# Graph network and expert layer: x loads behind the destination list, and a routing loop with float32 one-hots and one number

## What was changed

In the first stage the 492 filling elements of the destination list are issued first, and ScalarE waits for the whole destination list before it issues its loads of x. In the routing, partition and window become one number, entry = 128 * (number + 1) + partition, where number counts windows from 0 to 195 over both choices. ScalarE scales the one-hot of the chunk (204 columns) by it, into float32, and the one-hot of the place is written in float32, so that one float32 matmul per choice replaces two in bfloat16.

```diff
@@ -261,6 +261,9 @@
         def _(block):
             @block.sync
             def _(sp):
+                if LAST < GE:
+                    before = dst[(NG - 1) * GE - (GE - LAST):(NG - 1) * GE].rearrange("(a e) -> a e", a=1)
+                    sp.dma_start(raw_d[GT - 1:GT, NT - 1, LAST:GE], before).then_inc(loaded_d, 16)
                 for raw, x, got in ((raw_d, dst, loaded_d), (raw_s, src, loaded_s)):
                     if raw is raw_s:
                         sp.wait_ge(filled, 1)
@@ -270,10 +273,6 @@
                             sp.dma_start(raw[0:full, t, :], rows(x, t, full)).then_inc(got, 16)
                     tail = x[(NG - 1) * GE:E].rearrange("(a e) -> a e", a=1)
                     sp.dma_start(raw[GT - 1:GT, NT - 1, 0:LAST], tail).then_inc(got, 16)
-
-                if LAST < GE:
-                    before = dst[(NG - 1) * GE - (GE - LAST):(NG - 1) * GE].rearrange("(a e) -> a e", a=1)
-                    sp.dma_start(raw_d[GT - 1:GT, NT - 1, LAST:GE], before).then_inc(loaded_d, 16)
                 sp.wait_ge(rows_ready, 1)
                 for t in range(NT):
                     sp.dma_start(mod_rows[t * GT:(t + 1) * GT, :], b_mod[:, t, :]).then_inc(stored, 16)
@@ -285,6 +284,7 @@
             @block.scalar
             def _(act):
                 act.wait_ge(cleared, 1)
+                act.wait_ge(loaded_d, 16 * (NT - (GT == 1) + 1 + (LAST < GE)))
                 for b in range(K["late_x"], S.NB):
                     load_x(act, K, S, x, b)
 
@@ -1886,15 +1886,15 @@
         slot_f, slot_i = T.sb("slot_f", [P, NW, 2]), T.sb("slot_i", [P, NW, 2], I32)
         chunk_i, place_i = T.sb("chunk_i", [P, NW, 2], I32), T.sb("place_i", [P, NW, 2], I32)
         chunk, place = T.sb("chunk", [P, NW, 2]), T.sb("place", [P, NW, 2])
-        hot = T.sb("hot", [P, RING, 2, P], BF16)
-        hot_p = T.sb("hot_p", [P, RING, 2, P], BF16)
-        hot_w = T.sb("hot_w", [P, RING, 2, P], BF16)
+        hot = T.sb("hot", [P, RING, 2, P])
         hot_c = T.sb("hot_c", [P, RING, 2, NS], BF16)
+        hot_v = T.sb("hot_v", [P, RING, 2, NS])
+        entry = T.sb("entry", [P, NW, 2])
         block_f, row_f, gap, gap_row, second, token_f = [
             T.sb(n, [P, NS]) for n in "block_f row_f gap gap_row second token_f".split()]
         ps_own = [T.ps(f"own{i}") for i in range(2)]
         ps_pre = [T.ps(f"pre{i}") for i in range(2)]
-        ps_p, ps_w = T.ps("p"), T.ps("w")
+        ps_v = T.ps("v")
 
         def half(v, i):
             return v[:, i * HALF:(i + 1) * HALF, :]
@@ -1935,10 +1935,9 @@
 
                     w = RING * i + b
                     act.wait_ge(matched, w + 1)
-                    act.activation(hot_p[:, b, :, :], hot[:, b, :, :], ACT.Copy, scale=K["part"][:, 0:1])
                     for n in range(2):
-                        ins = act.activation(hot_w[:, b, n, :], hot[:, b, n, :], ACT.Copy,
-                                             scale=num[:, one(w + (NW * n + 1))])
+                        ins = act.activation(hot_v[:, b, n, :], hot_c[:, b, n, :], ACT.Copy,
+                                             scale=at1(entry, w)[:, n:n + 1])
                     ins.then_inc(built, 1)
                 pace(act, NW, [(scales, 0)], RING)
 
@@ -1963,19 +1962,16 @@
                 for i in range(2):
                     mm = pe.matmul(ps_pre[i][:, 0:HALF * EX], tri[:, :], half(both, i), start=True, stop=True)
                 mm.then_inc(sums_in, 1)
-                for ps in (ps_p, ps_w):
-                    pe.matmul(ps[:, 0:NS], K["zeros"][:, 0:P], K["zeros"][:, 0:NS], start=True, stop=False)
+                pe.matmul(ps_v[:, 0:NS], K["zeros"][:, 0:P], K["zeros"][:, 0:NS], start=True, stop=False)
 
                 def places(i, b):
                     pe.wait_ge(built, RING * i + b + 1)
                     for n in range(2):
-                        pe.matmul(ps_p[:, 0:NS], hot_p[:, b, n, :], hot_c[:, b, n, :], start=False, stop=False)
-                        mm = pe.matmul(ps_w[:, 0:NS], hot_w[:, b, n, :], hot_c[:, b, n, :], start=False, stop=False)
+                        mm = pe.matmul(ps_v[:, 0:NS], hot[:, b, n, :], hot_v[:, b, n, :], start=False, stop=False)
                     mm.then_inc(used, 1)
                 pace(pe, NW, [(places, 0)], RING)
-                for ps in (ps_p, ps_w):
-                    mm = pe.matmul(ps[:, 0:NS], K["zeros"][:, 0:P], K["zeros"][:, 0:NS], start=False, stop=True)
-                mm.then_inc(token_in, 1)
+                pe.matmul(ps_v[:, 0:NS], K["zeros"][:, 0:P], K["zeros"][:, 0:NS], start=False, stop=True
+                          ).then_inc(token_in, 1)
 
             @block.vector
             def _(dve):
@@ -1985,7 +1981,13 @@
                 dve.tensor_tensor(both[:, :, :], hots[0][:, :, :], hots[1][:, :, :], ALU.add).then_inc(both_in, 1)
                 dve.wait_ge(counted, 1)
                 dve.tensor_copy(num[:, :], num_i[:, :])
-                dve.tensor_copy(num_b[:, :], num_i[:, :])
+                ins = dve.tensor_copy(num_b[:, :], num_i[:, :])
+                link(ins)
+                for n in range(2):
+                    ins = dve.tensor_scalar(entry[:, :, n], num[:, NW * n:NW * n + NW], float(P), K["part"][:, 0:1],
+                                            ALU.mult, ALU.add)
+                link(ins)
+                link(dve.tensor_scalar(entry[:, :, :], entry[:, :, :], float(P), None, ALU.add))
 
                 dve.wait_ge(sums_in, 1)
                 for i in range(2):
@@ -2046,16 +2048,14 @@
                     ins.then_inc(matched, 1)
                 pace(dve, NW, [(marks, 0)], RING)
                 dve.wait_ge(token_in, 1)
-                link(dve.tensor_copy(block_f[:, :], ps_w[:, 0:NS]))
+                link(dve.tensor_copy(block_f[:, :], ps_v[:, 0:NS]))
 
                 dve.tensor_scalar(gap[:, :], block_f[:, :], 0.0, None, ALU.is_equal)
-                dve.tensor_scalar(second[:, :], block_f[:, :], float(NW), float(NW * P), ALU.is_gt, ALU.mult)
-                dve.tensor_scalar(row_f[:, :], block_f[:, :], 1.0, float(P), ALU.subtract, ALU.mult)
+                dve.tensor_scalar(second[:, :], block_f[:, :], float(NW * P + P), float(NW * P), ALU.is_ge, ALU.mult)
+                dve.tensor_scalar(row_f[:, :], block_f[:, :], float(P), None, ALU.subtract)
                 link(dve.tensor_scalar(gap_row[:, :], num[:, 0:NS], float(P), K["part"][:, 0:1], ALU.mult, ALU.add))
-                dve.scalar_tensor_tensor(out=gap_row[:, :], in0=gap_row[:, :], scalar=float((2 * NW + 1) * P),
-                                         in1=gap[:, :], op0=ALU.add, op1=ALU.mult)
-                link(dve.tensor_tensor(row_f[:, :], row_f[:, :], ps_p[:, 0:NS], ALU.add))
-
+                link(dve.scalar_tensor_tensor(out=gap_row[:, :], in0=gap_row[:, :], scalar=float((2 * NW + 1) * P),
+                                              in1=gap[:, :], op0=ALU.add, op1=ALU.mult))
                 dve.tensor_tensor(token_f[:, :], row_f[:, :], second[:, :], ALU.subtract)
                 link(dve.tensor_tensor(row_f[:, :], row_f[:, :], gap_row[:, :], ALU.add))
                 link(dve.tensor_scalar(token_f[:, :], token_f[:, :], 0.0, float(NW * P - 1), ALU.max, ALU.min))
```

## What the kernel has to compute

```python
edge_index = jnp.stack([src, dst])     # dst is sorted; 212500 edges, 12500 nodes, self loops added again inside
x = x + gnn(layernorm(x), edge_index, ...)   # a GCN layer and two attention layers
x = x + ffn(layernorm(x)[None], ...)[0]

# ffn: 8 experts, each row goes to its best two
logits = xn @ Wr + br
top_vals, top_idx = jax.lax.top_k(logits, 2)
w = jax.nn.softmax(top_vals, axis=-1)
for e in range(8):
    h = gelu(xn @ W1[e] + b1[e])
    y = y + (h @ W2[e] + b2[e]) * w_full[..., e, None]
```

## The kernel as it stood

| what | value |
|---|---|
| median of three runs | 7976.61 us |
| the profiled execution's own time | 7985.21 us |
| its span | 7983.4 us |
| mean granted clock of TensorE | 0.86 of full |
| busy TensorE / VectorE / ScalarE / GpSimd | 60% / 60% / 21% / 63% |
| x loads issued by ScalarE | from 10.28 us |
| destination list processed | from 47.64 us |
| routing loop | 6976 to 7073 us |

### Its profile

One profiled execution on the slowest core, in us unless ns is written; L12 is line 12 of the kernel. 1 busy time (PEld: TensorE's weight loads), 2 busy tenths in 40 slices (PEclk: granted clock), 3 DMA queues, 4 the chain that ended last, 5 costly groups with the idle time before them and its releaser, 6 DMA issues. The chain is left out here.

```text
span 7983.4 us, 161931 instructions
## 1 busy us (share of the span) xinstructions
PE 4750.3 (60%) x25092; PEld 3767.3 (47%) x25110; DVE 4761.5 (60%) x12318; ACT 1654.4 (21%) x7177; POOL 5038.1 (63%) x5293
## 2 busy tenths in 40 slices
PE   3444444444445666666666656666666665789994
PEld 3433333333334444444444444444444444569993
DVE  7722222222226777777777777777777777754445
ACT  3400000000003111111111221111111112563331
POOL 0177777777764777777777447777777775025552
PEclk9999999999997778887778777887777787779997
DMA  5511111111115555555555445555555554412226
GB/s 202 171 29 29 29 29 29 29 29 29 29 25 151 139 138 139 138 138 139 139 137 140 112 124 138 139 139 138 138 137 136 137 140 116 132 57 70 70 70 221
DMA packets 535795, 852.44 MB, mean 107 GB/s; under 512 B 150727, under 2 KB 382400, under 8 KB 528286
## 3 DMA queue, kind: packets, MB, share of 16 engines
q0 software_dynamic: 227424, 539.88, 26.9%
q1 hardware_dynamic: 265512, 274.99, 11.9%
q10 hardware_dynamic: 42006, 30.02, 1.2%
HBM read 750.79 MB, written 82.11 MB: 104 GB/s over the span
## 5 line engine op out<-in xcount | busy, mean ns | idle before, releaser
L776 POOL DMA_INDIRECT gat_rows<-gat_table,gat_idx x3254 | 3098.4, 952 | 1055.1 <-issue 949.5
L902 PE MATMUL gat_ps_sum<-gat_msg,gat_hot 128*128 128x260 f32 x6656 | 2302.9, 506 | 1138.4 <-DVE feat L922 1135.0
L902 PEld LDWEIGHTS gat_ps_sum<-gat_msg,gat_hot 128*128 128x128 f32 x6656 | 1580.6, 249 | 1524.4 <-DVE gat_msg L958 1171.7
L776 POOL DMA_INDIRECT gcn_rows<-gcn_table,gcn_idx x1614 | 1526.5, 946 | 788.5 <-issue 480.4
L902 PE MATMUL gcn_ps_sum<-gcn_rows,gcn_hot 128*128 128x64 f32 x3328 | 812.5, 426 | 1175.6 <-DMA gcn_rows<-gcn_table,gcn_idx 613.2
L902 PEld LDWEIGHTS gcn_ps_sum<-gcn_rows,gcn_hot 128*128 128x128 f32 x3328 | 740.6, 328 | 1257.5 <-issue 663.9
L922 DVE SCALAR_TENSOR_TENSOR feat<-gcn_ps_sum,in_first,feat 128x64 f32 x416 | 118.0, 284 | 1514.6 <-PE gcn_ps_sum L902 1514.6
L885 PEld LDWEIGHTS gat_ps_near<-gat_tab,gat_hot_t 128*128 128x128 bf16 x6656 | 274.3, 102 | 783.7 <-issue 459.8
L885 PE MATMUL gat_ps_near<-gat_tab,gat_hot_t 128*128 128x24 bf16 x6656 | 312.7, 178 | 447.3 <-DVE gat_hot L934 444.1
L934 DVE TENSOR_TENSOR gat_hot<-gat_count,mod_t 128x512 f32<-128x512 f32 x832 | 567.0, 682 | 0.0
L958 DVE TENSOR_TENSOR gat_msg<-gat_rows,gat_ps_as 128x1024 f32<-128x1024 f32 x416 | 503.1, 1209 | 42.3 <-issue 41.5
(11 more groups left out here) (302 smaller groups left out, 6519.2 us busy)
## 6 DMA issues: line engine op xcount, KB each, us to landing
gat_mod<-mod_rows SPq DMA_DIRECT2D x832, 128.0 KB
gat_ahead<-gat_table SPq DMA_DIRECT2D x6400, 1.0 KB
gi_mods<-mod_rows SPq DMA_DIRECT2D x52, 1024.0 KB, 4.5
gat_rows<-gat_table,gat_idx POOLq DMA_INDIRECT x3254
gcn_ahead<-gcn_table ACTq DMA_DIRECT2D x3200, 0.2 KB
gcn_ahead<-gcn_table SPq DMA_DIRECT2D x3200, 0.2 KB
gat_ahead<-gat_table ACTq DMA_DIRECT2D x3072, 1.0 KB
gcn_rows<-gcn_table,gcn_idx POOLq DMA_INDIRECT x1614, 2.5
```

The costliest lines, as they stand in the source:

```text
L776: pool.indirect_dma_start(B["rows"][:, j, k, :], None, table, bass.IndirectOffsetOnAxis(ap=B["idx"][:, j, k:k + 1], axis=0)).then_inc(rows ...
L902: mm = pe.matmul(B["ps_sum"][b][:, 0:width], B["hot"][:, j, k, :], rhs, start=(k == 0), stop=(k == CH - 1))
```

## Measured

Run time stayed within half a per cent, down by 0.47%.

The changed kernel took 7938.45 us (median of five runs, 7936.08 to 7942.54), the kernel before 7976.61 us beside it: 38.2 us less, a ratio of 0.9953 with a 95% interval of 0.9938 to 0.9967. The forecast was 7950 us.

The account below looks back on a forecast made before the run. The prediction took the late destination list to hold the start and ScalarE to limit the routing loop before. It summed 7977 - 10 (first stage) - 17 (loop) = 7950 us, with a range of 7928 to 7974.

Parts of the forecast that it names:

- the x loads keep the list away: First stage: VectorE idles until the destination list lands at 47.64 us, because ScalarE's five x loads fill the DMA engines.
- the list lands at about 15 us with x held back: First stage: with x held back the destination list should land at about 15 us, estimated from the few small transfers alone.
- only 10 of the 32 us are kept at the start, between 2 and 18: First stage: it should end some 10 us earlier, between 2 and 18, though the list comes 32 us earlier.
- the padding transfer and ScalarE's issuing would now run late: First stage: SyncE's small padding transfer runs into the x loads; ScalarE's issuing takes 40 us and ends near 60.
- the work behind passes this on: After the first stage: a long run of VectorE work passes the roughly 10 us gain on.
- ScalarE limits the loop before: Routing loop before: ScalarE busy for all of 20.00 us, about 0.97 us a window, from 0.49 and 0.68.
- The forecast's 0.80 us a window: Changed routing loop: 0.80 us a window over 98 windows, with ScalarE's copies about 0.71 and VectorE 0.7 to 0.75.
- TensorE, never idle, raises its clock: Changed routing loop: a TensorE that is never idle should raise its clock from 0.50, if not to full.
- 17 us are won in the loop: Routing loop: 97 us become 79, a gain of 17 us.
- about 1.4 for four float32 passes: Changed routing loop: at granted clock 0.50, four passes of 204 columns take about 1.4 us, from 2.98 for 392 columns.
- the two passes over zeros: A little after the loop before: these took about half the 392-column price for their width, as earlier dense work raised the clock.
- The strongest way to a slower kernel: Routing loop: clock stays at 0.50, 1.4 us a window, loop 137 us, kernel about 8007 us; slower by over 0.2%: 0.11.

## Looking back

### Why the prediction was right in direction and too small

The main cause of the measured 38.2 us is two independent savings on the path that sets the end. About 21 us come from the first stage, where the destination list no longer stands behind the loads of x and behind the source list, and about 17.7 us from the routing loop, where ScalarE was the limit and lost a third of its instructions. With the loads alone changed the kernel gained 22.3 us, with the routing alone 16.2, together 38.5. The forecast of 7950 us had 10 and 17 us for the two.

**That the x loads keep the list away: right, but not they alone.** With both changes of the first stage VectorE got the list at 23.73 us instead of 47.64. With x held back and the order left as it was, 14.2 us were won. With the 492 filling elements issued first and x not held back, 11.7 us were won, and the list came at 32.27 us: its place behind the source list counted as well, which the forecast did not name.

**That the list lands at about 15 us with x held back: wrong.** It took until 23.73 us. The forecast took the lists for small transfers that are over in a moment. One transfer of each list has 103 rows, and with x held back the DMA share stood at 0.07, about one engine of sixteen, at 25 GB/s for ten microseconds in which only the lists were under way. Sent as 96 and 7 rows, the list was there at 16.14 us. The Trainium skill, in "DMA: Bandwidth & Descriptors", section "Why a DMA increments its semaphore by 16 and not by 1", states that a transfer uses the largest number of engines up to 16 that divides the rows on both sides, so that 127 partitions run on one; 103 is a prime as well, and by that rule, the trace agrees.

**That only 10 of the 32 us are kept at the start, between 2 and 18: the term that was mis-sized.** It measured 21 us, outside its range. Of the 23.9 us by which the list came earlier 20.9 were passed on, where the forecast had given up 22 of 32. Its reason was that the padding transfer and ScalarE's issuing would now run late, because both meet the x loads; the issuing was carried over as 40 us of work and put to end near 60 us. Started 13.5 us later, the x loads were all issued at 55.4 us, where before they were at 55.1. So the 40 us were not the price of the issuing. The queue was held up: from 24 to 48 us the DMA engines of the kernel before were busy for a mean share of only 0.31 to 0.69, though loads of x still waited to be issued. Two runs show what held it up. With x held back until the destination list had landed, which was at 33.44 us as the filling elements still came last, the same five loads were issued in 18.19 us; and in the changed kernel, where the source list's 103 rows were still on their way when the x loads began, they took 26.75 us, and 18.95 with the 103 rows split. The slow list transfers beside them are what made the issuing long. The padding did become the last wait, as forecast, but for 2 us only: it landed 8.7 us after its issue.

**That the work behind passes this on: right.** From TensorE's first turn to the first row of x it took 52.8 us in the kernel before and 52.7 in the changed one.

**That ScalarE limits the loop before: right; its prices were read loosely.** With TensorE at full clock but ScalarE's work unchanged, a window still took 0.98 us and the kernel's time did not move. The rows of 0.49 and 0.68 us from which the forecast made up its 0.97 add up to 1.17; they overlap by about 0.09 us each, and from one window to the next it is 0.99 us. The two copies that remain, put at 0.71 us, took 3.09 us for eight, which is 0.77 a window, and VectorE's one-hots, put at 0.7 to 0.75, took 0.76. The forecast's 0.80 us a window covered both; the changed loop ran at 0.78 when settled.

**That TensorE, never idle, raises its clock, and that 17 us are won in the loop: right, 17.7 measured.** The first windows ran 1.36 us apart at a granted clock of 0.50, as forecast with about 1.4 for four float32 passes. The row used for that, 2.98 us for four passes of 392 columns, gives 1.55 by columns, so the 1.4 came out but does not follow from it; and the two passes over zeros in 0.51 us are two thirds of the price by that row and not half. In the stretch in which the clock changed TensorE was busy all the time; afterwards it was 1.00 and stayed. This start costs about 2 us (three to four windows at 1.36 instead of 0.78). It was the full clock, not the mixed one that the forecast allowed for. VectorE, with its four one-hots at 0.19 us apiece, was then the limit, so a window took 0.78 us all the same. The strongest way to a slower kernel was a clock that stays at 0.50 and a kernel of about 8007 us. It did not come: the float32 passes left TensorE no pause while the clock was low, and the clock rose in every trace of the changed loop. With two more bfloat16 passes a window in the loop of before, which took TensorE's pauses away at the start, it rose too.

### What to carry to other kernels

A half-rate TensorE beside a busy engine was here no reason to fear dearer matmuls: look at what limits the loop, take that away, and look whether the passes leave TensorE a pause. The float32 passes that took 1.36 us a window at a granted clock of 0.50 were hidden behind VectorE's 0.78 at 1.00. When a small transfer gates the start, issue all of its pieces first and hold back the bulk loads behind it, and then look at the DMA share in the stretch: a share near a sixteenth, 0.07 here, was one transfer of 103 rows, and 96 and 7 rows in its place brought the list 7.6 us earlier. A duration of issuing that was measured beside other transfers holds waits: the same five loads took 40.00, 26.75 or 18.19 us, so it must not be carried over as work.

### What the runs showed of the hardware

- A transfer of 103 rows of 2 KB ran at 25 GB/s with 0.07 of the DMA engines busy, and its slowness reached other transfers: the issue of the piece behind it took 3.02 and 8.70 us instead of 0.32, and the five loads of up to 1.8 MB on another queue 26.75 us instead of 18.95.
- The granted clock depended on what went before. In the loop before, TensorE paused a little in each window of 0.98 us (busy for 17.57 of 20 us), and the clock stood at 0.50 for all of its 97 us. With two more passes a window there was no pause at first (busy for all of 4.00 us from 6970 us on, the stretch in which the clock rose), and then it stayed at 1.00 for the other 90 us although TensorE again paused in each window, and for longer than before (busy for 14.18 of 20 us, 0.28 us idle before each first pass). The Trainium skill, in "TensorE: Matmul & The Clock Gate", section "Part 1: The HAM clock gate (the "warmup" mystery)", gives the clock's two states as 1.2 and 2.4 GHz; by that, the trace agrees: every stretch of these loops reads 0.50 or 1.00, but for the one in which the clock changes.
- Passes in bfloat16 and in float32 raised the clock alike: from 0.50 over a stretch at 0.72 to 1.00 with float32, over one at 0.57 with bfloat16.
- A float32 matmul of 204 columns stood in the trace as two passes, and two such matmuls took 1.36 us at a granted clock of 0.50.
